# Two of four weight tiles asked for by ScalarE's DMA queue instead of SyncE's

## The diff under test

The loop on SyncE asks for the first two weight tiles only. ScalarE asks for the third and fourth behind its load of the scalars. Semaphores, destinations and sizes stay; SyncE's later requests follow directly on the second tile.

```diff
@@ SyncE
-            for i in range(KC):
+            for i in range(HALF):
                 sp.dma_start(wgt[:, i, :], weight[i * P:(i + 1) * P, :]).then_inc(wgt_loaded[i], 16)
             for j in range(4):
                 load_x(0, j)
@@ ScalarE
             act.dma_start(par[:], scalars).then_inc(par_loaded, 16)
+            for i in range(HALF, KC):
+                act.dma_start(wgt[:, i, :], weight[i * P:(i + 1) * P, :]).then_inc(wgt_loaded[i], 16)
             act.wait_ge(wgt_mean, 1)
```

## The computation

```python
# layer 1: everything waits for the statistics of the whole weight (512 x 512)
h = relu(layernorm(x))
w_norm = (weight - mean(weight)) / std(weight, ddof=1)
weight_q = round(abs(clip(w_norm / wgt_alpha, -1, 1)) * 7) / 7 * sign(w_norm) * wgt_alpha
support = relu(act_quant(h) @ weight_q)          # act_quant: 15 levels
x = x + adj @ act_quant(support)
# layer 2
h = relu(layernorm(x))
s = (adj + adj.T) * 0.5 + I
x = x + 1e-8 * ones @ (dinv[:, None] * s * dinv[None, :]) @ h
```

## The kernel as it stood

| | before |
|---|---|
| time, median of 3 runs | 484.27 us (484.16 to 484.41) |
| profiled execution, its own time | 484.05 us |
| span in the profile | 482.1 us |
| TensorE busy | 472.7 us (98%) |
| VectorE busy | 348.7 us (72%) |
| ScalarE busy | 246.8 us (51%) |
| SyncE's queue (q1), share of 16 DMA engines | 60.5%, 97.40 MB |
| ScalarE's queue (q10), share of 16 DMA engines | 0.1%, 0.13 MB |
| chain that ended last | PE 95%, DVE 2%, DMA 1% |

### One profiled run, no edit

The page is one execution under the profiler, slowest core; times in us unless marked ns, Lnnn a source line. Parts: engine busy times, 40 slices in busy tenths (PEclk is TensorE's granted clock), DMA queues, the critical chain, the costliest instruction groups (busy, mean ns, idle before and its releaser), DMA issues.

```text
span 482.1 us, 6405 instructions
## 1 busy us (share of the span) xinstructions
PE 472.7 (98%) x2117; PEld 378.2 (78%) x2123; DVE 348.7 (72%) x497; ACT 246.8 (51%) x389; POOL 85.6 (18%) x155
## 2 busy tenths in 40 slices
PE   6899999999999999999999999999999999999997
PEld 2466667888888888888888888888888888888886
DVE  6998887557777966665767765439988858857685
ACT  4797787786698555532231231116685333354430
POOL 4545520131520320000000000002500200403400
PEclk9999999999999999999999999999999999999999
DMA  8996568999999455556555666737994796999984
GB/s 284 345 303 257 193 206 255 338 375 243 332 291 329 139 205 182 175 200 206 202 177 181 204 208 196 232 131 199 190 245 127 177 263 238 221 268 215 284 185 162
DMA packets 45832, 110.41 MB, mean 229 GB/s; under 512 B 4208, under 2 KB 6512, under 8 KB 45808
## 3 DMA queue, kind: packets, MB, share of 16 engines
q1 hardware_dynamic: 38992, 97.40, 60.5%
q0 software_dynamic: 6528, 12.58, 14.8%
q10 hardware_dynamic: 288, 0.13, 0.1%
HBM read 105.91 MB, written 4.19 MB: 228 GB/s over the span
## 4 chain that ended last, share of the span: by engine, by line
PE 95%; DVE 2%; DMA 1%; issue 0%; SPq 0%; ACT 0%; DVEq 0%
PE bank L1405 60%; PE bank L1508 31%; PE bank L1363 3%; DMA wgt<-in_weight 1%; PE bank L1352 1%; PE bank L1376 1%; DVE bn L803 1%; SPq L318 0%; DVE x_sb L1334 0%; DVE xq L830 0%; DVE y L822 0%; DVE wgt L999 0%; DVE wst L962 0%; DVE wgt_q L1010 0%; DVE wgt L1007 0%
## 5 line engine op out<-in xcount | busy, mean ns | idle before, releaser
L1405 PE MATMUL bank<-moving,w_hi 128*128 (+1 forms) x762 | 256.6, 391 | 0.1
L1405 PE MATMUL bank<-moving,w_lo 128*128 128x512 f32 (+1 forms) x506 | 197.1, 389 | 0.0
L1405 PEld LDWEIGHTS bank<-moving,w_hi 128*128 128x128 f32 x762 | 143.0, 188 | 30.6 <-issue 0.4
L870 DVE TENSOR_TENSOR w_lo<-stage_t,w_hi 128x640 fp32r<-128x640 f32 (+2 forms) x78 | 78.4, 1005 | 80.2 <-ACT w_hi L606 80.2
L606 ACT ACTIVATE w_hi<-stage_t 128x640 fp32r<-128x640 f32 (+2 forms) x78 | 68.6, 880 | 121.6 <-PE bank L1405 113.9
L1405 PEld LDWEIGHTS bank<-moving,w_lo 128*128 128x128 f32 x506 | 95.0, 188 | 19.4
L1508 PE MATMUL bank<-w_hi,moving 128*128 128x512 f32 x300 | 92.4, 389 | 0.0
L1508 PEld LDWEIGHTS bank<-w_hi,moving 128*128 128x128 f32 x300 | 56.2, 188 | 11.8 <-DVE w_lo L944 0.2
L1508 PE MATMUL bank<-w_lo,moving 128*128 128x512 f32 x150 | 58.4, 389 | 0.0
L1508 PE MATMUL bank<-third_hi,moving 128*128 128x512 f32 x144 | 44.4, 389 | 0.0
L504 POOL DMA_DIRECT2D stage_a<-in_adj_t x8 | 10.7, 1343 | 177.5 <-DMA stage_a<-in_adj_t 153.6
(11 more groups left out here) (134 smaller groups left out, 456.8 us busy)
## 6 DMA issues: line engine op xcount, KB each, us to landing
stage_t<-in_adj_t SPq DMA_DIRECT2D x38, 512.0 KB, 3.8
stage_a<-in_adj SPq DMA_DIRECT2D x30, 512.0 KB, 4.9
stage_a<-in_adj_t SPq DMA_DIRECT2D x28, 512.0 KB, 5.4
stage_t<-in_adj_t SPq DMA_DIRECT2D x32, 320.0 KB, 5.6
stage_a<-in_adj SPq DMA_DIRECT2D x16, 448.0 KB, 6.3
stage_t<-in_adj_t SPq DMA_DIRECT2D x16, 384.0 KB, 5.2
stage_a<-in_adj SPq DMA_DIRECT2D x16, 384.0 KB, 5.4
stage_t<-in_adj_t POOLq DMA_DIRECT2D x12, 512.0 KB, 11.1
```

Of the source, the lines that this page charges most:

```text
L870: nc.vector.tensor_tensor(lo[:, first:cols], from_transpose(c, n, j)[:, first:cols], hi[:, first:cols].bitcast(F32), ALU.subtract).then_in ...
L1405: mm = nc.tensor.matmul(bank[:, t % BANKS, :], w[:, i * P:(i + 1) * P], mov, start=(first and m == 0), stop=(last and m == len(passes) - 1))
```

## Expected

The prediction took VectorE's chain of weight-tile moments to bound the first 7 us and TensorE the rest; 484.27 + 0.65 us from the second tile's lateness gave 484.9 us, with a range from 484.1 to 485.7 us.

## On the chip

New time over old: 1.0018, so close to no change.

| | before | changed |
|---|---|---|
| time, median of 22 runs each, in turn | 484.19 us (483.53 to 484.45) | 485.16 us (484.38 to 485.94) |
| ratio | | 1.0018, 95% interval 1.0012 to 1.0024 |
| profiled execution, its own time | 484.05 us | 485.38 us |
| its span | 482.1 us | 483.4 us |
| TensorE busy | 472.7 us | 474.0 us |

The 22 times of the changed kernel fall into two groups, seven from 484.38 to 484.61 us and fifteen from 484.89 to 485.94 us; the profiled execution is one of the second group.

What follows compares the result with a forecast made beforehand.

Steps and rivals of the forecast that it cites:

- Only 0.17 us can be won, as VectorE was busy up to then: At the start, VectorE idled only 0.17 us before the fourth weight tile; the rest from 4.47 us was its own work.
- 1.85: At the start, the us VectorE spends from needing the second tile at 4.47 us to the fourth tile's moments, without idling.
- The DMA engines are full, and a second queue adds no bandwidth: From 2.4 us on, share 1.01 to 1.04, 365 to 397 GB/s; a second queue only divides the bandwidth.
- The second tile lands up to 1.0 us later: In the start's loads, with two queues sharing evenly, the second weight tile comes fourth in bytes, up to 1.0 us later.
- the prediction's own 0.72 us: In the start's loads, the time that 256 KB take at 365 GB/s.
- That lateness sets the loss, and the fourth tile is only 0.4 us late and hidden under it: At VectorE's start, the second tile's lateness less some slack costs roughly 0.7 us; the fourth's some 0.4 us is hidden.
- What the start loses reaches the end almost whole: Behind the fourth tile's moments at 6.49 us TensorE is 95% of the chain, so a start loss should reach the end.
- The time, 484.9 us, from 484.1 to 485.7, most likely within 0.2%: Whole kernel: 484.9 us likeliest; chance 0.63 within 0.2%, 0.33 slower by over 0.2%, 0.04 faster by over 0.2%.

## Afterwards

### Why the prediction was right in direction and range, and where it missed

The change moved the third and fourth weight tile to ScalarE's queue, which lets SyncE ask for x 0.9 us earlier. The kernel went from 484.19 to 485.16 us, ratio 1.0018 (1.0012 to 1.0024). The main cause: x tiles now run beside the last weight tile on DMA engines that are about full, and the fourth tile lands 1.03 us later although it was asked for 0.45 us sooner. VectorE's moments of it began at 7.52 us instead of 6.49, and the whole rest of the kernel hangs on them. With x held back until the first weight tile had landed, and both tiles still in ScalarE's queue, they began at 6.53 us and the kernel took 484.34 us. With two x tiles put ahead of the fourth weight tile in SyncE's queue, and no weight tile in ScalarE's, they began at 8.39 us and it took 485.73 us.

How the fourth tile is late is narrower than that. A tile lands in sixteen parts, and VectorE waits for the last. Fifteen parts of the fourth tile had landed by 6.64 us (6.36 before) and the sixteenth at 7.50 us (6.47 before). With x held back the last two parts landed at 5.76 and 5.77 us. Two thirds of the changed kernel's executions (15 of 22) took over 484.8 us, and one of eleven with x held back, so it is the early x requests that make the long executions common. They are not the only way to one: with x left where it was and only the order of the weight tiles changed, a profiled execution of 485.28 us had such a late part too.

Point by point:

- *Only 0.17 us can be won, as VectorE was busy up to then.* Somewhat too low. VectorE's instructions overlap a little, and it also started the third tile late. From the second tile's moments to the fourth's it needed 1.62 us when no tile was late, not 1.85; so the wait to be won was 0.40 us. With x held back in the kernel before, the fourth's moments began 0.36 us sooner. With the fourth tile alone in ScalarE's queue it caused no wait at all, and the kernel was still not faster: 484.60 us, for 484.25 before.
- *The DMA engines are full, and a second queue adds no bandwidth.* Right as to bandwidth: 348 GB/s from 2.4 to 6.5 us in the changed kernel, 350 before. Full they were not throughout: the share was 0.88 from 3.6 to 5.4 us.
- *The second tile lands up to 1.0 us later.* Near: it landed at 5.34 us for 4.22, 1.12 us later, and its moments began 0.90 us later. Two tiles more at the prediction's own 0.72 us would be 1.44 us; what takes that to 1.0 is not said, so the closeness is in part luck.
- *That lateness sets the loss, and the fourth tile is only 0.4 us late and hidden under it.* This is the step that failed. With 1.62 us from the second tile's moments at 5.37, the fourth's could have begun at 6.99 us, a loss of 0.50. They began at 7.52, a loss of 1.03, because the fourth tile landed 1.03 us late and not 0.4. The 0.4 us came from counting bytes at the mean rate, and for fifteen of the sixteen parts it was right and hidden (0.28 us late, at 6.64 us). The last part, 0.86 us behind them, was no term of the sum. The second tile's delay is not needed for a loss either: with the second tile on time and two x tiles ahead of the fourth, in one queue, the kernel lost 1.5 us.
- *What the start loses reaches the end almost whole.* Right, but something was added on the way: in the profiled executions TensorE's large products began 1.03 us later (19.06 us for 18.03) and the kernel's own time was 1.33 us longer. ScalarE paused 0.33 us longer near 34 us, and TensorE waited 0.28 us near 43.7 us where it had waited 0.02. All three kernels in which ScalarE asked for weight tiles have this wait (0.28 to 0.31 us), the five others do not. The prediction had no term for it. Why ScalarE pauses is not shown.
- *The time, 484.9 us, from 484.1 to 485.7, most likely within 0.2%.* The measured 485.16 us lies in the range, 0.26 us above the forecast. The forecast rise of 0.65 us was 0.97 by the medians. It came this near with the wrong tile as its cause and without the second wait, so the number owes something to luck.

An estimate from these figures: had the last part of the second and of the fourth tile come with the fifteenth, at 4.93 and 6.64 us, the fourth's moments would have begun at about 6.66 us, 0.17 us late, and with TensorE's 0.28 us the kernel would have taken about 484.6 us. The seven shortest executions of the changed kernel took 484.38 to 484.61 us.

Three things stay open. What holds up a single part of a tile, and why early x requests make this common, was not tried; that makes the step from one x tile ahead of the fourth (0.1 us later) to two (1.9 us) uneven, as only the second trace has a late part (0.94 us later without it). The pause of ScalarE has no cause yet. And the ratios with x held back (1.0007, 0.9998 to 1.0016) and of the change (1.0018, 1.0012 to 1.0024) have intervals that overlap, and every trace is one execution, so that the recovery rests on times and traces together.

### What to carry to other kernels

Moving a load to an idle engine's queue makes its request earlier, and also every request that stood behind it; on full DMA engines the ones freed are then rivals of the one that was moved. Look at the last transfer that the chain waits for, and at what now runs beside its last bytes. Before that, compare the time by which a request can come sooner with the idle time in front of its reader: here 0.17 us before the fourth tile, and no run began its moments more than 0.36 us sooner. And follow the loss to the end of the kernel: a wait far from the edit (0.28 us here) can belong to it.

### What the runs showed of the hardware that was not expected

- A 256 KB load can have moved all but a few packets and be a microsecond from landing: in the changed kernel 0.52 of 0.53 MB of ScalarE's queue had moved by 6.5 us, and the reader started at 7.52 us. Of the sixteen parts of that tile one landed 0.86 us after the other fifteen; with two x tiles ahead of it in one queue, 1.07 us after them.
- The requests behind a weight tile in the same queue seem to slow it as well: with x held back in the kernel before, the fourth tile landed at 5.75 us instead of 6.47. With two x tiles between the third and fourth tile the third landed at 6.38 us for 5.36, though it stood ahead of them.
- Times vary more under such load: 22 runs of the changed kernel span 1.56 us (484.38 to 485.94), 22 of the kernel before 0.92 us (483.53 to 484.45).
- Two more requests at ScalarE's start went with a pause of ScalarE 0.33 us longer some 33 us later, and with 0.28 to 0.31 us more of waiting on TensorE, in three kernels of three.
